# Attention scores in 32-row tiles, four pairs of heads in four shared banks

### What is the reference?

```python
q, k, v = (to_heads(t) for t in jnp.split(seq @ w_qkv, 3, axis=-1))
q = q * d ** (-0.5)
q_land = q.reshape(b, h, m, l, d).mean(axis=3)
k_land = k.reshape(b, h, m, l, d).mean(axis=3)
attn1 = softmax(einsum('bhid,bhjd->bhij', q, k_land))       # tokens x landmarks
attn2 = softmax(einsum('bhid,bhjd->bhij', q_land, k_land))  # landmarks x landmarks
attn3 = softmax(einsum('bhid,bhjd->bhij', q_land, k))       # landmarks x tokens
out = attn1 @ moore_penrose_pinv(attn2) @ (attn3 @ v)
out = out + depthwise_conv(v, res_kernel)                   # 33 taps along the tokens
out = out.transpose(0, 2, 1, 3).reshape(b, n, h * d) @ w_out + b_out
x = x + out
```

### Which lines change?

Each score tile now takes 32 rows of TensorE and two heads; four such tiles write to banks 0 to 3. The score steps of attn3 no longer alternate between banks, and a chunk's scores are issued together instead of in two groups. Half of the sums of attn3's exponentials moves from DVE to matmuls with a matrix of ones. M1, the row maxima for attn1, becomes bf16 and is turned by a matmul with a bf16 identity. In images with a follower, ACT copies the output projection with its bias out of PSUM, and POOL adds it to X1 (DVE did both in one operation); two of the four landmark maxima of a chunk go through banks 2 and 3; and the values of a chunk are computed within that chunk, no longer in the next one.

```diff
-HALF = 64
-M1_N = HALF + 4
+ROWS = 32
+M1_N = 3 * ROWS + 2
...
-        QBDb, land_shift = sb(whole, "QBDb", [128, NH, LM], BF16), sb(whole, "land_shift", [HALF + 1, 4 * LM], BF16)
+        QBDb, land_shift = sb(whole, "QBDb", [128, NH, LM], BF16), sb(whole, "land_shift", [3 * ROWS + 1, 2 * LM], BF16)
...
-        M1 = sb(whole, "M1", [128, NT, M1_N])
-        QBD, KBD, KBDb = sb(whole, "QBD", [128, 4, LM]), sb(whole, "KBD", [128, 4, LM]), sb(whole, "KBDb", [128, NH, LM], BF16)
-        IAb, ONb, hm4 = sb(whole, "IAb", [128, 4, LM], BF16), sb(whole, "ONb", [128, 128], BF16), sb(whole, "hm4", [128, 4])
+        M1 = sb(whole, "M1", [128, NT, M1_N], BF16)
+        QBD, KBD, KBDb = sb(whole, "QBD", [128, 2, LM]), sb(whole, "KBD", [128, 2, LM]), sb(whole, "KBDb", [128, NH, LM], BF16)
+        IAb, ONb, IDb = sb(whole, "IAb", [128, 2, LM], BF16), sb(whole, "ONb", [128, 128], BF16), sb(whole, "IDb", [128, 128], BF16)
...
+        def rt_banks(follows):
+
+            return (0, 1) if follows else (6, 7)
...
+            def finish(b, c):
+
+                wait(wo_taken, b * NCH + (c + 1))
+                chunk = X1[:, b, CW * c:CW * (c + 1)]
+                p.tensor_tensor(chunk, chunk, Z[:, c % 2, :], ALU.add).then_inc(fin, 1)
+
...
+                finish(b, 0)
                 for c in range(2, NCH):
                     halo(b, c)
-                wait(sim_ready, b * SIMS + SIMS)
...
+            def landmark_max(b, c, pairs):
+
+                for p in pairs:
+                    if p < 2:
+                        bank, before = aux(b, ("m3", c * PAIRS + p))
+                        dve.wait_ge(aux_ready[bank], before + 1)
+                        v.tensor_reduce(pm3[:, p, c:c + 1], PS[:, AUX[bank], 0:CW], axis=AX.X, op=ALU.max).then_inc(aux_free[bank], 1)
+                    else:
+                        dve.wait_ge(pair_ready[p - 2], b * NCH + (c + 1))
+                        v.tensor_reduce(pm3[:, p, c:c + 1], PS[:, p, 0:CW], axis=AX.X, op=ALU.max).then_inc(pair_free[p - 2], 1)
...
             def normalise(b, c):
 
                 dve.wait_ge(nd_ready, b * NCH + (c + 1))
-                num, den = nd_banks(c)
-                v.reciprocal(rec[:], PS[:, den, 0:CW])
+                v.reciprocal(rec[:], PS[:, DEN_BANK, 0:CW])
                 v.drain()
-                v.tensor_tensor(Y[:, c % 2, :], PS[:, num, 0:CW], rec[:], ALU.mult).then_inc(nd_free, 1)
...
+            def add_residual(b, c, follows):
+
                 v.drain()
                 dve.wait_ge(res_turned, b * NCH + (c + 1))
-                v.tensor_tensor(Y[:, c % 2, :], PS[:, 4, 0:CW], Y[:, c % 2, :], ALU.add).then_inc(y_ready, 1)
+                v.tensor_tensor(Y[:, c % 2, :], PS[:, rt_banks(follows)[0], 0:CW], Y[:, c % 2, :], ALU.add).then_inc(y_ready, 1)
...
+            def chunks(b):
+
+                for c in range(NCH):
+                    if c >= 1:
+                        add_residual(b, c - 1, True)
+                    landmark_max(b, c, (0, 1))
+                    landmark_max(b, c, (2, 3))
+                    normalise(b, c)
                 v.drain()
-                dve.wait_ge(sim_done, b * SIMS + (u + 1))
...
+                v.tensor_reduce(m3[:], pm3[:], axis=AX.X, op=ALU.max, negate=True).then_inc(m3_ready, 1)
+                add_residual(b, NCH - 1, True)
...
+            def last_chunks(b):
+
+                for c in range(NCH):
+                    normalise(b, c)
+                    add_residual(b, c, False)
+                    if c >= 1:
+                        finish(b, c - 1)
+                finish(b, NCH - 1)
 
...
-                act.wait_ge(sim_ready, b * SIMS + (u + 1))
+                act.wait_ge(sim_ready, b * ISSUED + (u + 1))
                 if u >= 2:
                     act.wait_ge(av_tiles, b * NB + (u - 1))
-                    for j in range(2):
-                        act.wait_ge(summed[j], b * NB + (u - 1))
-                first, slot = sim_first(u), 2 * (u % 2)
-                a.activation(E3[:, slot:slot + 2, :].rearrange("p t (j c) -> p j t c", j=2),
-                             PS[:, first:first + 2, :].rearrange("p j (t c) -> p j t c", t=2), ACT.Exp).then_inc(sim_done, 1)
+                    act.wait_ge(summed, b * NB + (u - 1))
+                slot = 2 * (u % 2)
+                a.activation(E3[:, slot:slot + 2, :].rearrange("p t (j c) -> p j t c", j=PAIRS),
+                             PS[:, 0:PAIRS, 0:2 * S3].rearrange("p j (t c) -> p j t c", t=2), ACT.Exp).then_inc(sim_done, 1)
 
             def exp1(b, c, g):
 
-                act.wait_ge(sim_ready, b * SIMS + (NB + 2 * c + g + 1))
+                act.wait_ge(sim_ready, b * ISSUED + (NB + c + 1))
                 if g == 0 and not (b == 0 and c < 2):
                     act.wait_ge(nd_ready, b * NCH + (c - 1))
-                a.activation(E1[:, c % 2, g:g + 3:2, :], PS[:, 0:2, 0:CW], ACT.Exp).then_inc(sim_done, 1)
+                a.activation(E1[:, c % 2, 2 * g:2 * g + 2, :], PS[:, 2 * g:2 * g + 2, 0:CW], ACT.Exp).then_inc(sim_done, 1)
...
+            def projection_out(b, c):
+
+                act.wait_ge(wo_ready, b * NCH + (c + 1))
+                if not (b == 0 and c < 2):
+                    act.wait_ge(fin, b * NCH + (c - 1))
+                a.activation(Z[:, c % 2, :], PS[:, rt_banks(True)[1], 0:CW], ACT.Identity, bias=bo).then_inc(wo_taken, 1)
...
-            row_half = [slice(0, HALF), slice(HALF, 2 * HALF)]
+            pair_rows = [slice(ROWS * p, ROWS * (p + 1)) for p in range(PAIRS)]
 
             def scores3(b, u):
 
-                first = sim_first(u)
-                if u >= 2:
-                    pe.wait_ge(sim_done, b * SIMS + (u - 1))
+                if u >= 1:
+                    pe.wait_ge(sim_done, b * DONE + u)
                 elif b > 0:
-                    pe.wait_ge(nd_free if u == 0 else fin, b * NCH)
-                for j in range(2):
-                    row = slice(HALF * j, HALF * j + 1)
-                    mm(PS[:, first + j, :], ONb[row, :], land_shift[row, :].unsqueeze(1).to_broadcast([1, 2, S3]), start=True, stop=False)
+                    pe.wait_ge(wo_taken, b * NCH)
+                    pe.sem_inc(gate, 1)
+                    pe.wait_ge(y_ready, b * NCH)
+                for p in range(PAIRS):
+                    row = slice(ROWS * p, ROWS * p + 1)
+                    mm(PS[:, p, 0:2 * S3], ONb[row, :], land_shift[row, :].unsqueeze(1).to_broadcast([1, 2, S3]), start=True, stop=False)
                 for t in range(2):
-                    for j, rows in enumerate(row_half):
-                        last = mm(PS[:, first + j, S3 * t:S3 * (t + 1)], kT[rows, 128 * (2 * u + t):128 * (2 * u + t + 1)],
+                    for p, rows in enumerate(pair_rows):
+                        last = mm(PS[:, p, S3 * t:S3 * (t + 1)], kT[rows, 128 * (2 * u + t):128 * (2 * u + t + 1)],
                                   QBD[rows].rearrange("p h m -> p (h m)"), start=False, stop=(t == 1))
                 last.then_inc(sim_ready, 1)
 
             def values3(b, u):
 
-                pe.wait_ge(sim_done, b * SIMS + (u + 1))
+                pe.wait_ge(sim_done, b * DONE + (u + 1))
+                if b > 0 and u == 0:
+                    pe.wait_ge(nd_free, b * NCH)
                 for t in range(2):
                     tt = 2 * u + t
-                    for p in range(PAIRS):
-                        last = mm(PS[32 * p:32 * (p + 1), 2, 0:128], VP[:, tt, 32 * p:32 * (p + 1)],
-                                  E3[:, 2 * (u % 2) + t, 128 * p:128 * (p + 1)], start=(tt == 0), stop=(tt == NT - 1))
+                    for p, rows in enumerate(pair_rows):
+                        mm(PS[rows, AV_BANK, 0:128], VP[:, tt, 32 * p:32 * (p + 1)],
+                           E3[:, 2 * (u % 2) + t, 128 * p:128 * (p + 1)], start=(tt == 0), stop=(tt == NT - 1))
+                for p, rows in enumerate(pair_rows):
+                    last = mm(PS[rows, SUM_BANK, 0:128], K[:, K_ON:K_ON + 32], E3[:, 2 * (u % 2) + 1, 128 * p:128 * (p + 1)],
+                              start=(u == 0), stop=False)
                 last.then_inc(av_tiles, 1)
 
             def sums3(b):
 
-                for j in range(2):
-                    pe.wait_ge(summed[j], (b + 1) * NB)
-                    for p in range(PAIRS):
-                        last = mm(PS[32 * p:32 * (p + 1), 3, 0:128], K[:, K_ON:K_ON + 32], SUM3[j][:, 128 * p:128 * (p + 1)],
-                                  start=(j == 0), stop=(j == 1))
+                pe.wait_ge(summed, (b + 1) * NB)
+                for p, rows in enumerate(pair_rows):
+                    last = mm(PS[rows, SUM_BANK, 0:128], K[:, K_ON:K_ON + 32], SUM3[:, 128 * p:128 * (p + 1)], start=False, stop=True)
                 last.then_inc(sums_ready, 1)
...
-                    last = nc.tensor.transpose(PS[0:M1_N, AUX[bank], 128 * j:128 * (j + 1)], M1[:, TPC * c + j, :], ident)
```

(124 more changed lines are left out.)

### Where does the old version spend its time?

The page is one execution under the profiler, slowest core; times in us unless marked ns, Lnnn a source line. Parts: engine busy times, 40 slices in busy tenths (PEclk is TensorE's granted clock), DMA queues, the critical chain, the costliest instruction groups (busy, mean ns, idle before and its releaser), DMA issues. The chain is left out here.

```text
span 799.3 us, 16686 instructions; the slowest of 8 cores (787.5 to 799.3 us)
## 1 busy us (share of the span) xinstructions
PE 698.0 (87%) x6190; PEld 376.8 (47%) x6190; DVE 605.2 (76%) x1199; ACT 522.4 (65%) x1159; POOL 391.4 (49%) x357
## 2 busy tenths in 40 slices
PE   0998888889898989867799899999999999999885
PEld 0444444444444444444488844445444544445431
DVE  2698888888888888766389957676858685786566
ACT  3599998999999999764489835543554365534320
POOL 3488888888888888645055325110531044103200
PEclk9999999999999999999999979999999999999887
DMA  8243332523333331000000000001000010001001
GB/s 267 98 173 116 109 114 98 165 113 121 120 119 120 120 119 61 1 1 2 0 1 1 2 1 1 1 1 60 2 1 1 18 44 1 1 1 60 2 1 59
DMA packets 7936, 45.86 MB, mean 57 GB/s; under 512 B 688, under 2 KB 2736, under 8 KB 3376
## 3 DMA queue, kind: packets, MB, share of 16 engines
q1 hardware_dynamic: 7856, 44.79, 15.8%
HBM read 40.07 MB, written 4.72 MB: 56 GB/s over the span
## 5 line engine op out<-in xcount | busy, mean ns | idle before, releaser
L714 PE MATMUL PS<-c_FP,c_Wd 128*64 128x288 f32 x768 | 108.0, 416 | 0.7 <-ACT c_FP L544 0.7
L349 DVE SCALAR_TENSOR_TENSOR X<-PS,c_bias_o,X 128x576 f32<-128x576 f32 x128 | 98.3, 802 | 1.8 <-PE PS L683 1.8
L1488 ACT ACTIVATE E<-PS 128x768 f32<-128x768 f32 x48 | 38.9, 811 | 74.9 <-PE PS L1647 74.9
L368 DVE TENSOR_REDUCE c_raw<-X 128x3 f32<-128x768 f32 x96 | 86.9, 929 | 0.2 <-issue 0.2
L254 POOL TENSOR_TENSOR c_hx<-X 128x1152 f32<-128x1152 f32 x32 | 84.2, 2632 | 3.8 <-DVE c_wcs L381 3.5
L701 PE MATMUL PS<-X,c_wcs 128*32 128x384 f32 (+1 forms) x768 | 78.4, 498 | 1.0 <-ACT c_FP L544 0.2
L261 POOL TENSOR_TENSOR c_sum<-X 128x1152 f32<-128x1152 f32 x31 | 71.0, 2290 | 4.9 <-issue 4.6
L1413 DVE RECIPROCAL rec<-PS 128x384 f32<-128x384 f32 x24 | 61.2, 2549 | 16.0 <-PE PS L1680 16.0
L1367 POOL TENSOR_TENSOR E<-E 128x512 f32<-128x512 f32 x32 | 45.4, 1419 | 55.1 <-ACT E L1480 55.1
L1480 ACT ACTIVATE E<-PS 128x1024 f32<-128x1024 f32 x36 | 36.9, 1024 | 52.4 <-DVE E L1447 24.1
L518 ACT ACTIVATE junk<-X 128x2304 bf16<-128x2304 f32 x32 | 68.8, 2149 | 2.1 <-DMA X<-in_x 1.3
(11 more groups left out here) (203 smaller groups left out, 1595.7 us busy)
## 6 DMA issues: line engine op xcount, KB each, us to landing
X<-in_x SPq DMA_DIRECT2D x32, 1152.0 KB, 6.2
out<-X SPq DMA_DIRECT2D x3, 1152.0 KB, 4.2
out<-X SPq DMA_DIRECT2D x1, 768.0 KB, 3.3
c_T<-in_tables SPq DMA_DIRECT2D x1, 609.5 KB, 10.9
TM<-in_skew SPq DMA_DIRECT2D x1, 512.0 KB, 8.5
TNP<-in_skew SPq DMA_DIRECT2D x1, 384.0 KB, 10.2
out<-X SPq DMA_DIRECT2D x1, 384.0 KB, 2.3
K<-in_consts SPq DMA_DIRECT2D x1, 377.0 KB, 8.7
```

Of the source, the lines that this page charges most:

```text
L349: v.scalar_tensor_tensor(out_rows(X1[:, b % MINE, :], half, par), PS[:, O_BANK + par:O_BANK + par + 3:2, 0:YCOLS].rearrange("p h (i w) -> ...
L368: v.tensor_reduce(raw2[:, n % 2, KK * k:KK * (k + 1)], part, axis=AX.XY, op=ALU.max)
L714: last = mm(PS[64 * h:64 * (h + 1), Y_BANK + half, Y_COLS], Wd[:, m % 2, 64 * dx:64 * (dx + 1)], FP[:, i0:i0 + 2 * per - 1:2, dx:dx + WW], ...
```

### How long did it take before?

| what | value |
|---|---|
| median of 3 runs | 800.41 us (799.66 to 801.14) |
| profiled execution | 801.07 us; span of the slowest core 799.3 us |
| spans of the 8 cores | 787.5 to 799.3 us, mean granted clock 0.973 to 0.987 |
| TensorE (PE) busy | 698.0 us, 87% of the span |
| VectorE (DVE) busy | 605.2 us, 76% |
| ScalarE (ACT) busy | 522.4 us, 65% |
| GpSimd (POOL) busy | 391.4 us, 49% |
| first and last score matmul of attn3 (L1585) | start at 462.4 and 745.5 us |
| 32-row matmuls of the convolution (L683) | 512 records of 446 ns mean, busy 55.4 us |
| DVE reciprocal of a chunk (L1413) | 24 of 2549 ns, 61.2 us |

### What was expected?

The prediction took TensorE to bound the attention stage. Savings of about 15 us in score steps, about 12 in chunks with a follower and 4 in the last image sum to 31 us: 769 us, range 756 to 789.

### Faster or slower?

Change in run time: -4.6%.

The changed kernel takes 762.32 us (median of 4 runs, 760.35 to 767.11), the kernel before 800.03 us in the same comparison: a ratio of 0.9536, with a 95% interval of 0.949 to 0.9581. The time moved by 38 us; 769 us was forecast, in a range of 756 to 789.

What follows compares the result with a forecast made beforehand.

Steps and rivals of the forecast that it cites:

- TensorE bounds the steps: Attention stage, attn3 score steps included: TensorE sets the time, busy 63.01 of 65 us and 29.00 of 30 us.
- Score steps: attn3: scores fall from 1.13 to about 0.7 us a step; 0.4 us net over 36 steps, about 15 us saved.
- The price of the sums: attn3 score steps: the new sum matmuls on TensorE cost 0.25 us a step.
- Chunks with a follower: 18 chunks of 7.65 us: L1644 loses about half of 1.9 us, 0.7 us taken for each, about 12 us saved.
- DVE's chain: Chunks with a follower: reciprocal, multiply, add and four maxima nearly match TensorE's work, so 0.7 of some 1.0 us is gained.
- Single score banks: Steps wait for ACT, chunks for DVE: some 0.3 us a step, 0.2 a chunk, about 815 us; unlikely, slower 0.07.
- Last image: Its chunks step by 5.75 us; one score wait fewer gives 0.7 us, six times: 4 us saved.
- The sum: Whole kernel: savings of steps, chunks with a follower and last image add to 31 us, giving 769 us.

### Why was the prediction right on the whole, and where it was wrong?

**The main cause.** TensorE set the score steps of attn3 (nine in an image, each of two 128-token tiles), and 32-row score tiles made its work there shorter. Those steps gave 24.7 of the 38.5 us that the span lost (7.27 in the first image and 5.80 in each of the other three). In a step the scores take 0.55 us of TensorE instead of 1.06, from start to start, and their constants (the matmuls that start each score bank) 0.12 instead of 0.32. The whole change but with the sums left on DVE took 777.79 us; the kernel before with only the sums moved to TensorE took 799.70 us, no different from 799.99 us before in the same comparison. So it is not the relief of DVE alone that made the kernel faster; the move of the sums is worth 15.5 us, but only on top of the shorter scores. The tiles alone, without the rest of the change, were not run: their part is read from the spacing of the matmuls in a step.

**TensorE bounds the steps: right.** Its matmuls stand back to back in the steps of both kernels, but for short waits: the kernel before waits for DVE's maxima (3.2 us in nine places from 470 us on), the changed one 0.62 us for the exponential in the second step of an image. Holding M1, the row maxima for attn1, in float32 again cost 4.6 us; each turn of M1 (its transposition on TensorE) then takes 0.17 us more, 4.1 us over 24 turns.

**Score steps, 15 us forecast, 24.7 measured: too small.** The forecast's 0.4 us a step came from 0.43 us off the scores, 0.1 off the constants, an unnamed part for the turn of M1, and 0.25 us as the price of the new sum matmuls. The first three are the mis-sized terms. From start to start the scores lost 0.51 us and the constants 0.20. A turn lengthens a step by 0.30 us instead of 0.58, so that most steps with a turn lost 0.77 us, and 0.89 to 1.08 where the old step had also waited for DVE's maxima; steps without one lost 0.50. The price of the sums was about right: they take 0.33 us, and the value matmuls ahead of them give 0.12 back. What the forecast did not see is that they are no pure cost. In the old kernel the move cost 0.08 us a step, and with the new tiles it is what lets the steps become short: with the sums left on DVE, ACT's exponential waits for DVE's add, and nine steps take 22.82 us instead of 20.18.

The Trainium skill (TensorEngine Tiling (Array Packing), Theoretical Speedup) gives up to 2 times for a small dimension of at most 64 and up to 4 times for one of at most 32; by an estimate from these two figures that is up to another factor of 2 here. The trace agrees, with 1.06 us to 0.55.

**Chunks with a follower, 12 us forecast, 7.4 measured: the step that failed.** A chunk is 384 tokens of attn1; in an image with a follower it also projects k, v and q of the next image. The forecast expected 0.7 us from each of 18 such chunks, with DVE's chain as what takes back the rest. A middle chunk gained 0.07 us (7.65 to 7.58). The scores did lose 1.2 us of TensorE time, but 0.66 us came back as a wait that the forecast had not looked for, and its cause is the order of ACT's program: the change puts the copy of v behind the chunk's second exponential, and the projection of q needs the PSUM bank of v. With that copy put back ahead of the exponential, and nothing else, the chunk takes 6.88 us, 0.77 less than before the change and so about what was forecast, and the kernel 750.35 us, 12.0 us less. So DVE's chain was not the limit at 7.58 us. The rest of the 1.2 us went into longer spacing. The turn of the residual takes 0.55 us from start to start instead of 0.32; the weight load behind it (L1751, 573.68 us) ends a wait of 0.27 us for ACT's bf16 copy of k. From the last value matmuls to the matmul behind them it is 0.97 us instead of 0.76; there the profile names no wait, and the cause stays open.

**Single score banks: right that they bring waits, and the bank that costs was another.** With one set of four score banks a step can start only when the exponential has read the step before. In full steps it has done so in time, as TensorE has 2.00 us of work there. Where a step has little else to do, the second of an image, TensorE waits 0.62 us and two score starts stand 1.89 us apart (542.45 to 544.34), against 1.93 before. In the chunks the output projection now shares a bank with the scores. With DVE reading that bank again instead of ACT, TensorE waits 0.55 us for it in a chunk, and the kernel takes 767.85 us. So the way by ACT and POOL is worth 5.5 us (4.4 of them in the chunks and tails of three images), by freeing a bank early.

The Trainium skill (TensorEngine Tiling (Array Packing), Restrictions and Gotchas, Gotcha 1) says that different row tiles write to different PSUM banks, which raises the pressure on PSUM. The runs agree: four tiles fill banks 0 to 3, and the wait of 0.55 us, with DVE reading the projection, is one for bank 1.

**Last image, 4 us forecast, 6.8 measured.** The mechanism of the steady chunks was right: value matmuls, reciprocal and multiply in a ring, 4.89 us from reciprocal to reciprocal (736.69 to 741.58) against 5.75. That is 0.86 us a chunk instead of 0.7, but only three of the five spacings gained it, and the last one grew from 4.28 us to 5.57: from the first reciprocal to the end the gain is 2.1 us. The other 4.7 us, which the forecast did not look at, lie ahead of it: from the first score matmul to the first reciprocal it was 14.10 us (748.39 to 762.49) and is 9.40 (716.71 to 726.11). There, the scores of the first two chunks no longer alternate with exponentials. In the same stretch the granted clock fell, to 0.50 before (756 to 763 us) and 0.57 after (723 to 727 us): the lower of TensorE's two levels, 1.2 GHz, for all of the one and most of the other. It fell after stretches in which the engine had gaps between its matmuls (busy 3.46 of 4 us before, 748 to 752, and 1.74 of 4 us after, 719 to 723). How much of the 4.7 us is due to the clock was not separated.

**The sum.** 31 us forecast, 38 measured. Steps and last image were set too low by 12.5 us together and the chunks too high by 4.6, so the total came nearer than its parts, and that is in part luck.

### What carries over to other kernels?

When a change shortens the engine that sets a stage, look for the engine just behind it: the sums on DVE cost nothing while TensorE took 2.9 us a step, and 15.5 us once it took 2.2. When a change reorders an in-order engine, follow each bank that the engine empties to the next matmul that wants it: one copy behind one exponential cost 12 us here. Count banks with the tiles, since four tiles that take four banks at once make every other user of these banks a possible wait.

### What did the runs show of the hardware?

Float32 matmuls issued in pairs that share their 32 rows still overlapped: the 16 records of a step's eight score matmuls (289 ns each) took 0.74 us, against 0.62 us when neighbours lie in different rows. I had expected 1.0 to 1.2 us. The weight loads of these steps span 0.66 us instead of 0.54. The Trainium skill (TensorE: Matmul & The Clock Gate, The mechanism) says that a weight load overlaps with running matmuls only where the row group differs; the run agrees in direction, with 0.12 us for it.

In the kernel with the sums left on DVE, DVE and POOL both add 128 x 512 float32 tiles, and of two adds that met, the one that started second was the long one:

```profile
555.23 1.27 POOL L1362 TENSOR_TENSOR E<-E 128x512 f32<-128x512 f32 x1 [0.24 <-ACT E L1495]
555.54 1.50 DVE L1459 TENSOR_TENSOR E<-E 128x512 f32<-128x512 f32 x1
...
558.33 0.69 DVE L1459 TENSOR_TENSOR E<-E 128x512 f32<-128x512 f32 x1
...
558.42 1.73 POOL L1362 TENSOR_TENSOR E<-E 128x512 f32<-128x512 f32 x1 [1.93 <-ACT E L1495]
```

DVE's add took 0.69 us where it started 0.09 us ahead of POOL's, and 1.50 us where it started 0.31 us behind; POOL's took 1.73 us in the first case and 1.27 in the second.
